# Pseudoinverse of the landmark attention: squaring only the residual, and applying its factors to the landmark values

## The chip, the core and the metric

One core of one Trainium2 chip runs the whole kernel. The metric is device microseconds of one execution, from the first to the last instruction on that core and what lies around it; a median of three runs is given. PE is TensorE (PEld its weight loads), DVE VectorE, ACT ScalarE, POOL GpSimd, SP SyncE.

## What is computed

The input is x of shape 4 x 32 x 32 x 256 in float32: four samples of 1024 tokens with 256 channels. Three layers follow one another: a self-attention with 32 features (here the conv layer), a Nystrom attention with 8 heads and 128 landmarks, and a mixture of 16 experts with two of them for each token.

```
x = conv_attention(x)                       # softmax(theta phi^T) g, W_out, added to x
t = t + nystrom(layernorm(t))
t = t + experts(layernorm(t))               # top 2 of 16, gelu between W1 and W2

def nystrom(x):                             # 8 heads of 32, m = 128 landmarks
    q, k, v = heads(x @ w_qkv.T);  q = q * SCALE
    q_l, k_l = means of q, k over runs of 8 tokens
    kernel_1 = softmax(q   @ k_l.T)         # 1024 x 128
    kernel_2 = softmax(q_l @ k_l.T)         # 128 x 128
    kernel_3 = softmax(q_l @ k.T)           # 128 x 1024
    attn = kernel_1 @ (pinv(kernel_2) @ (kernel_3 @ v))
    return attn @ w_out.T + b_out

def pinv(A):
    Ak = A.T / (n1 * ninf)                  # largest column and row sums
    for _ in range(6):
        Ak = Ak @ (2 I - A @ Ak)
    return Ak
```

With the residual R = I - A0 A (A0 the start), six rounds of this give (I + R^32) (I + R^16) ... (I + R) A0, or the same factors in another order, since all of them are powers of one matrix.

## The kernel before

It is written by hand in engine blocks: each engine has its own program in its own order, and semaphores connect them. The order of work is the order of the lines in these programs; no scheduler changes it. Samples run one after the other (`for i in range(B)`), and parts of the neighbouring samples are woven in. The experts come after the last sample, from about 620 us on. NT = 8 is the number of 128-row units of a sample and the number of heads; GH = 4 heads form one of NG = 2 groups. UNITS count through a sample: 0 to NT-1 are the conv attention, NT to 2NT-1 the landmark heads (stage 2), 2NT to 3NT-1 the 128-row units of kernel_1 (stage 3).

Stage 2 runs in slots s = 0 to 8 (PE's loop at L1120). In a slot PE closes the head before the last (`finish`, L935), turns the probabilities of one head (`turn_probs`, eight transpositions, L729), computes the scores of the next head (`scores`, L839), the values of the head before (`values`, L917: two rounds for each half of four column groups of 32), and then pieces of the pseudoinverse (`inverse_piece`). DVE scales the closed head into `W_sb` (`L1916`, `L1918`), takes maxima (`maxima`, L1470), copies the values (`out_t`, L1615) and evacuates the pieces. ACT takes the exponentials (L1327) and copies the turned probabilities (L1340). POOL writes routing cells of the sample before, one after an exponential or a turned copy (`write_in_heads`, L464).

The pieces of the inverse before the change: the matrix pair [R | X] lies in `RX`, X starting as the landmark kernel. A power piece multiplies R by the pair in one matmul of 256 columns a head (L1112); DVE copies the new R (L1876) and adds the second half to X (L1877). Five such rounds fill slots 2 to 6 and a part of slot 7, and a last one without the square (L1116) stands in slots 7 and 8. After this X is the sum over all powers.

Behind the slots PE forms the last queries (`queries`, L766) and the head values: X of each head times `W_sb` (`head_values`, L1155), which DVE scales into `Y_sb` (L1943). In stage 3 PE turns the probabilities of a unit, computes the scores two units ahead (L845), turns the inverses of the row sums (L729 from `inv_spread`), takes values (L922) and closes (L938); ACT has eight exponentials for each unit (L1332). DVE's `inverses` (L1604) gives the reciprocals of the row sums, from which POOL spreads `inv_spread` (`spread_inverses`, L517); the last two writes of cells stand on POOL's queue behind the first two of these, and in the last sample the gathering of the cells (L479) behind them. The loads of the expert weights that SP issues at L613 wait for the head values of the last sample.

## Time and profile before

| | us |
|---|---|
| median of 3 runs | 940.1 |
| the three runs | 941.2, 940.1, 939.8 |
| span of the profiled execution | 942.1 |
| the profiled execution's own time | not given beside its span |
| PE busy | 880.9 (93%) |
| DVE busy | 542.3 (58%) |
| ACT busy | 439.4 (47%) |
| POOL busy | 368.2 (39%) |
| mean granted TensorE clock | 0.989 |

Shares are of the span. The samples start one after the other at distances of some 150 us, and stages of one sample look alike in the next, so that the first sample stands for the others; the last differs, as the routing of tokens is woven into its slots on DVE. A row of a timeline gives the start in us, the duration, the engine, the line, the operation with its output and inputs, how many instructions the row sums up, and in brackets the idle time of the engine ahead of it and what ended it. Durations of matmuls in a row overlap the next row, so the time from start to start says what a step takes. The trace counts a float32 matmul in two parts: x16 in the slot's values are eight matmuls.

### The profile page before, as it was taken

What the parts mean: (1) busy time and instruction counts of PE and PEld (TensorE: products, weight loads), DVE (VectorE), ACT (ScalarE), POOL (GpSimd) and SP (SyncE); (2) the same over time, 40 slices, a digit from 0 to 9 for tenths busy, and PEclk for the clock granted to TensorE, in tenths of its full rate; (3) what the DMA queues carried; (4) which work ended last, traced back from release to release, by engine and by line L of the source; (5) the groups of instructions that cost most, each with busy time, mean ns of one, the idle gap of its engine ahead of it and who ended that gap; (6) DMA issues with size and microseconds to landing.
All of it is one profiled execution on the core that took longest, in us unless ns stands there. A gap on an engine that the chain in (4) does not pass through costs nothing.

```text
span 942.1 us, 21048 instructions
## 1 busy us (share of the span) xinstructions
PE 880.9 (93%) x6733; PEld 684.5 (73%) x6734; DVE 542.3 (58%) x1585; ACT 439.4 (47%) x981; POOL 368.2 (39%) x457
## 2 busy tenths in 40 slices
PE   8999989989999999999999999889999999999994
PEld 6666767565767666676756676678999999899983
DVE  4777747788757688674878785744652222222221
ACT  3624376623349543347662435844444444444440
POOL 3240003161313133222313122354776666666764
PEclk9999999999999999999999999989999999999997
DMA  4100000300000300000042005296544443343330
GB/s 123 47 0 2 1 2 34 102 1 2 1 1 5 109 25 1 2 1 2 34 146 90 2 1 152 77 329 164 77 72 76 67 67 57 58 65 63 59 54 3
DMA packets 49771, 51.23 MB, mean 54 GB/s; under 512 B 12832, under 2 KB 42912, under 8 KB 49696
## 3 DMA queue, kind: packets, MB, share of 16 engines
q0 software_dynamic: 16768, 19.01, 12.8%
q1 hardware_dynamic: 30608, 31.11, 10.4%
q8 instruction: 44, 0.72, 0.3%
q10 hardware_dynamic: 2320, 0.14, 0.2%
q14 instruction: 31, 0.25, 0.1%
HBM read 33.13 MB, written 19.06 MB: 55 GB/s over the span
## 4 chain that ended last, share of the span: by engine, by line
PE 69%; DVE 12%; issue 6%; DMA 6%; ACT 2%; POOL 2%; SPq 1%; ACTq 0%; POOLq 0%; DVEq 0%
PE PS L1212 12%; PE PS L1223 11%; PE PS L729 11%; PE PS L1112 8%; PE PS L766 6%; DVE neg_max L1470 3%; PE PS L839 3%; PE PS L845 3%; PE PS L938 3%; PE PS L917 2%; PE PS L834 2%; DMA low<-rows_scratch,token_of 2%; DMA out_dram<-low,row_of 2%; PE PS L1037 1%; PE PS L922 1%
## 5 line engine op out<-in xcount | busy, mean ns | idle before, releaser
L1470 DVE TENSOR_REDUCE neg_max<-PS 128x1 f32<-128x1024 f32 (+1 forms) x96 | 117.3, 1222 | 75.2 <-PE PS L845 34.6
L1212 PE MATMUL PS<-low 128*128 128x128 f32 x1264 | 155.8, 277 | 0.0
L2095 DVE TENSOR_SCALAR low<-PS,slot_gate 128x256 f32<-128x256 f32 x79 | 38.2, 484 | 197.4 <-PE PS L1223 125.8
L1212 PEld LDWEIGHTS PS<-low 128*128 128x128 f32 x1264 | 149.3, 194 | 0.2
L1223 PE MATMUL PS<-arena,low 128*128 x632 | 149.3, 379 | 0.0
L729 PE MATMUL PS<-ident,arena 128*128 128x128 f32 x1008 | 133.7, 277 | 10.1 <-ACT arena L1340 8.6
L729 PEld LDWEIGHTS PS<-ident,arena 128*128 128x128 f32 x1008 | 115.6, 144 | 31.4 <-issue 22.7
L1340 ACT COPY arena<-PS 128x1024 f32<-128x1024 f32 x96 | 98.4, 1025 | 84.4 <-PE PS L729 84.4
L1223 PEld LDWEIGHTS PS<-arena,low 128*128 128x128 f32 x632 | 114.1, 190 | 12.3
L1408 ACT ACTIVATE low<-PS 128x512 f32<-128x512 f32 x79 | 47.2, 597 | 157.3 <-PE PS L1212 157.3
L1327 ACT ACTIVATE arena<-PS,neg_max 128x1024 f32<-128x1024 f32 x64 | 71.4, 1115 | 88.7 <-DVE neg_max L1470 87.3
L464 POOL DMA_INDIRECT cells_scratch<-pick_no,place_i x48 | 46.7, 974 | 141.9 <-DVE place_i L1688 59.7
L566 POOL DMA_INDIRECT out_dram<-low,row_of x47 | 74.4, 1584 | 52.3 <-SPq L711 32.0
L1332 ACT ACTIVATE arena<-PS,neg_max 128x128 f32<-128x128 f32 x256 | 90.4, 398 | 7.4 <-DVE neg_max L1470 7.4
L1399 ACT COPY low<-arena 128x1024 f32 x79 | 82.6, 1046 | 17.9 <-issue 17.7
L485 POOL DMA_INDIRECT low<-rows_scratch,token_of x79 | 79.6, 1008 | 23.6 <-issue 19.0
L451 POOL TENSOR_SCALAR aggr<-aggr 128x1 f32<-128x1 f32 x64 | 15.1, 236 | 160.0 <-DVE aggr L1627 96.7
L1112 PE MATMUL PS<-arena 128*128 128x256 f32 x320 | 74.4, 386 | 0.0
L517 POOL COPY inv_spread<-head_inv 128x128 f32<-128x128 f32 x64 | 17.9, 308 | 130.6 <-DVE head_inv L1604 130.5
L1112 PEld LDWEIGHTS PS<-arena 128*128 128x128 f32 x320 | 59.1, 190 | 11.2 <-issue 4.0
L766 PE MATMUL PS<-arena,low 128*128 128x512 f32 x128 | 61.6, 604 | 4.9 <-DVE arena L1879 2.6
L564 POOL DMA_INDIRECT out_dram<-low,row_of x32 | 51.5, 1609 | 34.8 <-SPq L711 11.1
(279 smaller groups left out, 1374.4 us busy)
## 6 DMA issues: line engine op xcount, KB each, us to landing
arena<-in_L_ffn_W_dram SPq DMA_DIRECT2D x32, 512.0 KB, 7.9
out_dram<-t SPq DMA_DIRECT2D x4, 1024.0 KB, 9.2
arena<-in_x_dram SPq DMA_DIRECT2D x3, 1024.0 KB, 6.4
rows_scratch<-arena SPq DMA_DIRECT2D x4, 512.0 KB, 3.3
rows_scratch<-arena SPq DMA_DIRECT2D x8, 256.0 KB, 2.7
low<-rows_scratch,token_of POOLq DMA_INDIRECT x79, 3.0
out_dram<-low,row_of POOLq DMA_INDIRECT x79, 3.8
arena<-in_x_dram SPq DMA_DIRECT2D x2, 512.0 KB, 4.7
```

The lines of the kernel that those rows point to most:

```text
L485: pool.indirect_dma_start(xg[:, n % 4, :], None, rows, bass.IndirectOffsetOnAxis(ap=token_of[:, n:n + 1], axis=0)).then_inc(xg_loaded[n % ...
L566: ins = pool.indirect_dma_start(out_rows, to, y_sb[:, n % 4, :], None, bounds_check=last_row, oob_is_err=False, compute_op=ALU.add)
L729: mm = pe.transpose(PS[0:s.shape[1], dst_bank, n * P:n * P + s.shape[0]], s, ident[0:s.shape[0], 0:s.shape[0]])
L766: mm = pe.matmul(PS[0:m, bank, :], w[c], src[:, c, half * 512:half * 512 + 512], start=c == 0, stop=c == KC - 1)
L1112: mm = pe.matmul(bank[:, o:o + 2 * M], RX[:, g, h, 0, :], RX[:, g, h].rearrange("p r m -> p (r m)"), start=True, stop=True)
L1212: mm = pe.matmul(PS[:, 2 + p, hc * P:(hc + 1) * P], w1_now[:, p, c * H + hc * P:c * H + (hc + 1) * P], xgT[:, p, c, :], start=c == 0, stop ...
L1223: mm = pe.matmul(PS[:, 6 + p, 0:D], hT[:, p, c, :], w2_sb[:, bass.ds(e * (HC * D) + c * D, D)], start=c == 0, stop=c == HC - 1)
L1327: act.activation(Pm[:, u % 2, :], src, ACT.Exp, bias=neg_max[:, u % 2, 0:1], accum_out=row_sum[:, u % NT:u % NT + 1]).then_inc(s_exp, 1)
L1332: ins = act.activation(Pm[:, u % 2, o:o + M], src[:, o:o + M], ACT.Exp, bias=neg_max[:, u % 2, h:h + 1], accum_out=head_sum[:, u % 2, h:h ...
L1340: act.copy(PT[:, u % 2, :], PS[:, 2:4, :].rearrange("p b n -> p (b n)")).then_inc(t_act, 1)
L1399: act.copy(w1_now[:, p, :], w1_sb[:, bass.ds(e * (KC * H), KC * H)]).then_inc(w1_staged, 1)
L1470: dve.tensor_reduce(dst, src, AX.X, ALU.max, negate=True).then_inc(s_max, 1)
```

## The change

The pair [R | X] is gone. The landmark kernel A stays as it is (`A_sb`), and R and its five squares are kept in six tiles (`R_pow`; four of them in the new tile `later_powers`). A piece of the inverse squares one power for a group of four heads with one matmul of 128 columns for each head (L1125 of the changed kernel), and DVE copies the whole group at once (L1922, 128x512). X is never formed. Its six factors are applied to the landmark values instead: W becomes W + R_k W for k = 0 to 5, for teams of four heads.

One such step is `factor` on PE (L1138: four matmuls, in each the 32 columns of one head's W as weights and its power moving, in four column groups of one bank), `factor_out` on DVE (L1927: a copy to `Z_turned`), `factor_turned` on PE (L1145: one transposition) and `factor_added` on DVE (L1933: added to four heads of `W_sb`). Team 0 has two steps in each of the slots 5, 6 and 7. Team 1 has its six behind slot 8, with pieces of the following work between them (the list `between`); the head values follow, and the scores of unit 2NT+3 behind these. The scores of unit 2NT+1 move from slot 7 to slot 8. On DVE the maxima of units 2NT+1 and 2NT+2 and the first `inverses` stand between the steps of team 1, the maxima of 2NT+3 behind the scaling of the head values.

The diff, cut to its core:

```diff
-        RX = part(6, 2).rearrange("p (g h r m) -> p g h r m", g=NG, h=GH, r=2)
+        by_head = lambda ap: ap.rearrange("p (g h m) -> p g h m", g=NG, h=GH)
+        A_sb = by_head(part(6))
+        later_powers = sb("later_powers", [P, PINV_ITERS - 2, HEADS * M])
+        R_pow = [by_head(part(7)), by_head(part(23))] + [by_head(later_powers[:, k, :]) for k in range(PINV_ITERS - 2)]
...
+        Z_turned = low[:, 4880:4880 + P]
...
-        slot_pieces.update({h: pieces[POWERS + 4 * (h - 2):POWERS + 4 * (h - 1)] for h in range(2, NT)})
+        slot_pieces.update({k + 2: pieces[POWERS + NG * k:POWERS + NG * (k + 1)] for k in range(PINV_ITERS - 1)})
...
+        TEAM = GH
+        TEAMS = HEADS // TEAM
+        TEAM_BANK = (1, 0)
+        FACTOR_OPS = 2 * PINV_ITERS
+        team_factors = {s: (2 * (s - 5), 2 * (s - 5) + 1) for s in range(5, NT)}
...
+                    elif c == 0 and k == 2:
+                        pe.wait_ge(factor_read, i * TEAMS * FACTOR_OPS + FACTOR_OPS)
...
-                    elif p < PINV_ITERS - 1:
-
-                        for h in (2 * pair, 2 * pair + 1):
-                            o = (h % 2) * 2 * M
-                            mm = pe.matmul(bank[:, o:o + 2 * M], RX[:, g, h, 0, :], RX[:, g, h].rearrange("p r m -> p (r m)"),
-                                           start=True, stop=True)
                     else:
+
                         for h in range(GH):
-                            mm = pe.matmul(bank[:, h * M:(h + 1) * M], RX[:, g, h, 0, :], RX[:, g, h, 1, :], start=True, stop=True)
+                            mm = pe.matmul(bank[:, h * M:(h + 1) * M], R_pow[p][:, g, h, :], R_pow[p][:, g, h, :], start=True, stop=True)
                     mm.then_inc(pinv_mm, 1)
 
+                def factor(q, k):
+
+                    before = (i * TEAMS + q) * FACTOR_OPS + 2 * k
+                    if k == 0:
+                        pe.wait_ge(pr_used, i * UNITS + NT + TEAM * (q + 1))
+                    else:
+                        pe.wait_ge(factor_read, before)
+                    pe.wait_ge(pinv_ev, i * n_pieces + (piece_no[(k - 1, NG - 1)] if k else POWERS))
+                    for j in range(TEAM):
+                        n = PLACE[TEAM * q + j]
+                        mm = pe.matmul(PS[HD * j:HD * j + HD, TEAM_BANK[q], 0:M], W_sb[:, TEAM * q + j, :],
+                                       R_pow[k][:, n // GH, n % GH, :], start=True, stop=True, tile_position=(0, HD * j))
+                    mm.then_inc(factor_mm, 1)
+
+                def factor_turned(q, k):
+
+                    pe.wait_ge(factor_read, (i * TEAMS + q) * FACTOR_OPS + 2 * k + 1)
+                    pe.transpose(PS[:, TEAM_BANK[q], P:2 * P], Z_turned, ident[:]).then_inc(factor_mm, 1)
...
                 for s in range(NT + 1):
                     mine = slot_pieces.get(s, [])
                     if s >= 2:
                         finish(NT + s - 2)
+                    if s in team_factors:
+                        factor(0, team_factors[s][0])
                     for k in range(2):
                         if s < NT:
                             turn_probs(NT + s, k)
+                    if s in team_factors:
+                        factor_turned(0, team_factors[s][0])
                     if s == NT - 1:
                         pe.wait_ge(q_ready, i * 4 + 2)
                     for k in range(2):
                         if s < NT:
 
                             scores(NT + s + 1, k)
+                    if s in team_factors:
+                        factor(0, team_factors[s][1])
                     if s == 1:
                         bulk_done(15)
+                    if s == NT:
+                        for k in range(2):
+                            scores(2 * NT + 1, k)
                     if 1 <= s <= NT:
                         values(NT + s - 1)
-                    if s == NT - 1:
-                        for k in range(2):
-                            scores(2 * NT + 1, k)
-                    if s == NT:
-                        inverse_piece(*pieces[-1])
                     if s == 0:
                         queries(0)
-                    for piece in mine[0:2] if s < NT - 1 else mine[0:1]:
-                        inverse_piece(*piece)
+                        for piece in mine[0:2]:
+                            inverse_piece(*piece)
+                    else:
+                        for piece in mine[0:1]:
+                            inverse_piece(*piece)
                     if s == 1:
                         queries(1)
-                    for piece in mine[2:]:
+                    if s in team_factors:
+                        factor_turned(0, team_factors[s][1])
+                    for piece in mine[2 if s == 0 else 1:]:
                         inverse_piece(*piece)
 
                 def head_values(hs):
-                    pe.wait_ge(pr_used, i * UNITS + NT + hs[-1] + 1)
+                    pe.wait_ge(factor_read, (i + 1) * TEAMS * FACTOR_OPS)
                     for h in hs:
                         n = PLACE[h]
-                        mm = pe.matmul(PS[:, 0, n * HD:(n + 1) * HD], RX[:, n // GH, n % GH, 1, :], W_sb[:, h, :],
+                        mm = pe.matmul(PS[:, 0, n * HD:(n + 1) * HD], A_sb[:, n // GH, n % GH, :], W_sb[:, h, :],
                                        start=True, stop=True)
                     return mm
 
                 finish(2 * NT - 1)
-                queries(2)
+                between = [lambda: query_part(2, 0), lambda: query_part(2, 1),
+                           lambda: turn_probs(2 * NT, 0), lambda: turn_probs(2 * NT, 1),
+                           lambda: scores(2 * NT + 2, 0), lambda: scores(2 * NT + 2, 1),
+                           lambda: query_part(3, 0), lambda: query_part(3, 1),
+                           lambda: turn_probs(2 * NT + 1, 0), lambda: turn_probs(2 * NT + 1, 1)]
+                for k in range(PINV_ITERS):
+                    factor(1, k)
+                    for work in between[2 * k:2 * k + 1]:
+                        work()
+                    factor_turned(1, k)
+                    for work in between[2 * k + 1:2 * k + 2]:
+                        work()
                 head_values(range(HEADS)).then_inc(y_head_mm, 1)
+                for k in range(2):
+                    scores(2 * NT + 3, k)
                 for s in range(NT + 2):
-                    if s < NT:
+                    if 2 <= s < NT:
                         for k in range(2):
                             turn_probs(2 * NT + s, k)
                     for k in range(2):
-                        if s + 2 < NT:
+                        if 2 <= s and s + 2 < NT:
                             scores(2 * NT + s + 2, k)
...
-                    elif p < PINV_ITERS - 1:
-                        src = bank.rearrange("p (h r m) -> p h r m", r=2, m=M)
-                        mine = RX[:, g, 2 * pair:2 * pair + 2]
-                        dve.tensor_copy(mine[:, :, 0, :], src[:, :, 0, :])
-                        done(dve.tensor_tensor(mine[:, :, 1, :], src[:, :, 1, :], mine[:, :, 1, :], ALU.add))
                     else:
-                        done(dve.tensor_tensor(RX[:, g, :, 1, :], heads(bank), RX[:, g, :, 1, :], ALU.add))
+                        done(dve.tensor_copy(R_pow[p + 1][:, g], heads(bank)))
+
+                def factor_out(q, k):
+
+                    dve.wait_ge(factor_mm, (i * TEAMS + q) * FACTOR_OPS + 2 * k + 1)
+                    dve.tensor_copy(Z_turned, PS[:, TEAM_BANK[q], 0:P]).then_inc(factor_read, 1)
+
+                def factor_added(q, k):
+
+                    dve.wait_ge(factor_mm, (i * TEAMS + q) * FACTOR_OPS + 2 * k + 2)
+                    mine = W_sb[:, TEAM * q:TEAM * (q + 1), :]
+                    dve.tensor_tensor(mine, PS[:, TEAM_BANK[q], P:2 * P].rearrange("p (h d) -> p h d", d=HD), mine,
+                                      ALU.add).then_inc(factor_read, 1)
...
+                        head_sums(s - 2)
                     mine = slot_pieces.get(s, [])
+                    if s in team_factors:
+                        factor_out(0, team_factors[s][0])
+                        factor_added(0, team_factors[s][0])
                     if s < NT:
                         maxima(NT + s + 1)
+                    if s in team_factors:
+                        factor_out(0, team_factors[s][1])
                     if 1 <= s <= NT:
                         out_t(NT + s - 1)
-                    if s == NT - 1:
-                        maxima(2 * NT + 1)
-                        mine = mine[0:1]
-                    if s == NT:
-                        inverse_piece(*pieces[-1])
-                    for piece in mine:
+                    first = 2 if s == 0 else 1
+                    for piece in mine[0:first]:
+                        inverse_piece(*piece)
+                    if s in team_factors:
+                        factor_added(0, team_factors[s][1])
+                    for piece in mine[first:]:
                         inverse_piece(*piece)
                     if i >= 1:
                         early_steps(s)
+                for k in range(PINV_ITERS):
+                    factor_out(1, k)
+                    if k == 0:
+                        maxima(2 * NT + 1)
+                    factor_added(1, k)
+                    if k == 3:
+                        inverses(0)
+                        maxima(2 * NT + 2)
...
-                        inverses(0)
...
-                    if s + 2 < NT:
+                    if 1 <= s and s + 2 < NT:
```

How it moves instructions, at three places. In the orders a row gives the line, the operation, output and input tiles and the size, and how many in turn. First PE in one slot of stage 2 (`arena` holds R and the probabilities, `low` holds W and `Z_turned`). Before:

```order
L935 MATMUL PS<-stacked_ident,low 128x32
L729 MATMUL PS<-ident,arena 128x128 x8
L839 MATMUL PS<-arena,low 128x512
L839 MATMUL PS<-arena,q_lm_turned 128x512
L917 MATMUL PS<-arena 32x128 x8
L1112 MATMUL PS<-arena 128x256 x8
```

The same engine in slot 6 of the changed kernel:

```order
L944 MATMUL PS<-stacked_ident,low 128x32
L1138 MATMUL PS<-later_powers,low 32x128 x4
L738 MATMUL PS<-ident,arena 128x128 x8
L1145 MATMUL PS<-ident,low 128x128
L848 MATMUL PS<-arena,low 128x512
L848 MATMUL PS<-arena,q_lm_turned 128x512
L1138 MATMUL PS<-later_powers,low 32x128 x4
L926 MATMUL PS<-arena 32x128 x8
L1125 MATMUL PS<-later_powers 128x128 x4
L1145 MATMUL PS<-ident,low 128x128
L1125 MATMUL PS<-later_powers 128x128 x4
```

The powers have half the columns, a factor stands ahead of the turns and another ahead of the values, and each has its transposition behind the work that follows. Slots 2 to 4 have the powers alone, slot 7 the factors alone.

Second PE at the end of stage 2 and the begin of stage 3, before:

```order
L935 MATMUL PS<-stacked_ident,low 128x32
L917 MATMUL PS<-arena 32x128 x8
L1116 MATMUL PS<-arena 128x128 x4
L935 MATMUL PS<-stacked_ident,low 128x32
L766 MATMUL PS<-arena,low 128x512 x2
L1155 MATMUL PS<-low,arena 128x32 x8
L729 MATMUL PS<-ident,arena 128x128 x8
L845 MATMUL PS<-arena 128x256 x4
L766 MATMUL PS<-arena,low 128x512 x2
```

The last steps of the same stretch now (the rows ahead of them are four more steps with a piece of queries, turns or scores behind each matmul of theirs):

```order
L1138 MATMUL PS<-later_powers,low 32x128 x4
L738 MATMUL PS<-ident,arena 128x128 x4
L1145 MATMUL PS<-ident,low 128x128
L738 MATMUL PS<-ident,arena 128x128 x4
L1138 MATMUL PS<-later_powers,low 32x128 x4
L1145 MATMUL PS<-ident,low 128x128
L1191 MATMUL PS<-low,arena 128x32 x8
L854 MATMUL PS<-arena 128x256 x4
```

The head values (L1155 before, L1191 now) stand behind all six steps, and the scores of unit 2NT+3 (L854) behind them; before, these were the fourth scores of the stage, behind the head values too, with the second turns.

Third DVE at the same place, before (L1943 scales the head values, L1604 are the first reciprocals):

```order
L1879 TENSOR_TENSOR arena<-PS,arena 128x4x128
L1916 RECIPROCAL row_inv<-row_sum 128x1
L1918 TENSOR_SCALAR low<-PS,row_inv 128x32
L1943 TENSOR_TENSOR low<-PS,small 128x256
L1604 RECIPROCAL head_inv<-head_sum 128x8
L1470 TENSOR_REDUCE neg_max<-PS 128x8
```

And now:

```order
L1927 COPY low<-PS 128x128
L1933 TENSOR_TENSOR low<-PS,low 128x128
L1652 RECIPROCAL head_inv<-head_sum 128x8
L1518 TENSOR_REDUCE neg_max<-PS 128x8
L1927 COPY low<-PS 128x128
L1933 TENSOR_TENSOR low<-PS,low 128x128
L1927 COPY low<-PS 128x128
L1933 TENSOR_TENSOR low<-PS,low 128x128
L2014 TENSOR_TENSOR low<-PS,small 128x256
L1656 COPY arena<-PS 128x256
L1652 RECIPROCAL head_inv<-head_sum 128x8
L1518 TENSOR_REDUCE neg_max<-PS 128x8
```

The first reciprocals and the maxima of unit 2NT+2 are now ahead of the scaling of the head values; the second reciprocals and the maxima of unit 2NT+3 are behind it.

## Rows read from the trace of the kernel before

**Rows 1.** The page: chain that ended last, shares of the span by line.

```profile
PE PS L1212 12%; PE PS L1223 11%; PE PS L729 11%; PE PS L1112 8%; PE PS L766 6%; DVE neg_max L1470 3%; PE PS L839 3%; PE PS L845 3%; PE PS L938 3%; PE PS L917 2%; PE PS L834 2%; DMA low<-rows_scratch,token_of 2%; DMA out_dram<-low,row_of 2%; PE PS L1037 1%; PE PS L922 1%
```

**Rows 2.** Timeline of PE, slot 6 of sample 0: start us, us, engine line.

```profile
108.27 0.30 PE L935 MATMUL PS<-stacked_ident,low 128*128 128x32 f32 x2
108.41 1.07 PE L729 MATMUL PS<-ident,arena 128*128 128x128 f32 x8
109.41 0.69 PE L839 MATMUL PS<-arena,low 32*128 32x512 f32 x1
...
110.47 0.65 PE L917 MATMUL PS<-arena 128*32 128x128 f32 x16
111.04 3.72 PE L1112 MATMUL PS<-arena 128*128 128x256 f32 x16
114.60 0.30 PE L935 MATMUL PS<-stacked_ident,low 128*128 128x32 f32 x2
```

**Rows 3.** Timeline of DVE and ACT in the same slot.

```profile
110.58 1.23 DVE L1470 TENSOR_REDUCE neg_max<-PS 128x1 f32<-128x1024 f32 x1 [1.00 <-PE PS L839]
...
111.84 1.11 ACT L1327 ACTIVATE arena<-PS,neg_max 128x1024 f32<-128x1024 f32 x1 [1.32 <-DVE neg_max L1470]
```

**Rows 4.** Timeline of PE and DVE, end of stage 2 of sample 0.

```profile
118.44 1.16 PE L1116 MATMUL PS<-arena 128*128 128x128 f32 x8
119.43 0.31 PE L935 MATMUL PS<-stacked_ident,low 128*128 128x32 f32 x2
...
120.30 0.15 DVE L1916 RECIPROCAL row_inv<-row_sum 128x1 f32<-128x1 f32 x1
120.48 0.25 DVE L1918 TENSOR_SCALAR low<-PS,row_inv 128x32 f32<-128x32 f32 x1
120.88 0.64 PE L917 MATMUL PS<-arena 128*32 128x128 f32 x16 [1.14 <-DVE low L1918]
...
123.40 1.98 PE L766 MATMUL PS<-arena,low 128*128 128x512 f32 x4 [0.64 <-DVE arena L1879]
125.22 1.87 PE L1155 MATMUL PS<-low,arena 128*128 128x32 f32 x16
```

**Rows 5.** Windows: us, then busy (x) of PE, PEld, DVE, ACT, POOL, PEclk, DMA, GB/s.

```profile
131.50:153.50 22.00, 20.62 (x218) 15.52 (x216) 15.37 (x41) 22.00 (x103) 6.55 (x20) 1.00 0.01 2
...
543.51:544.66 1.15, 1.15 (x8) 0.40 (x5) 1.01 (x9) 0.78 (x1) 0.00 (x0) 1.00 0.00 0
569.89:570.93 1.04, 1.04 (x12) 0.79 (x9) 0.97 (x5) 0.67 (x1) 0.00 (x0) 1.00 0.00 0
```

**Rows 6.** Timeline of ACT: first exponential of unit 2NT+3, sample 0.

```profile
135.14 0.44 ACT L1332 ACTIVATE arena<-PS,neg_max 128x128 f32<-128x128 f32 x1
```

**Rows 7.** Groups by line, DVE: busy us, mean ns, idle before.

```profile
L1458 DVE COPY arena<-PS 128x512 f32<-128x512 f32 x40 | 27.0, 682 | 8.9 <-PE PS L729 4.4 <-PE PS L766 2.8 <-PE PS L1037 1.7
L1615 DVE COPY low<-PS 128x128 f32<-128x128 f32 x64 | 18.0, 281 | 4.0 <-PE PS L917 3.6
```

**Rows 8.** Timeline of PE, SP and POOL, last sample, from slot 8 on.

```profile
574.15 0.31 PE L935 MATMUL PS<-stacked_ident,low 128*128 128x32 f32 x2
...
581.84 0.37 SPq L613 DMA_DIRECT2D arena<-in_L_ffn_W_dram  x1
...
586.54 0.52 POOL L517 COPY inv_spread<-head_inv 128x128 f32<-128x128 f32 x2 [2.44 <-DVE head_inv L1604]
...
597.77 0.44 PE L729 MATMUL PS<-ident,inv_spread 128*128 128x128 f32 x2 [1.16 <-POOL inv_spread L517]
```

**Rows 9.** Chain of waits up to 597.77 in order of time: start, us, what.

```profile
587.22 8.16 DMA cells_scratch<-pick_no,place_i
```

**Rows 10.** Windows, columns as in rows 5: two at 340.90, one in sample 0.

```profile
340.90:344.30 3.40, 1.31 (x19) 0.77 (x20) 3.19 (x11) 2.11 (x3) 0.47 (x2) 1.00 0.00 0
344.30:347.70 3.40, 3.40 (x25) 2.59 (x26) 3.04 (x11) 1.01 (x1) 2.66 (x5) 0.50 0.00 0
119.40:123.40 4.00, 2.22 (x31) 1.83 (x30) 2.34 (x7) 4.00 (x25) 0.00 (x0) 1.00 0.01 4
```

76 lines of the change are left out of this document (38 added, 38 removed).

## The prediction

> **What bounds the kernel now.** I read three views. The chain of work that ended last [rows 1] puts the powers of the pseudoinverse (L1112) at 8% and the turning of probabilities at 11%, all on PE: PE is what a shorter inverse relieves, if it is late there. The timeline of one landmark slot [rows 2] says so: the slot runs from 108.27 to 114.60, 6.33 us, PE without a gap: closing of the head before .14, turns 1.00, scores 1.06, values .57, powers 3.56. Beside it DVE takes the maxima 1.23 and ACT the exponentials 1.11, which started after 1.32 idle [rows 3]: both have room. Third, behind the last slot [rows 4] PE waits 1.14 and .64 on DVE, and from 131.50 to 153.50 ACT is busy 22.00 of 22.00 us [rows 5]. So slots 2 to 7 are PE's; stage 3 is ACT's and starts when its queue of exponentials can run, for unit 2NT+3 at 135.14 [rows 6], 15.71 after slot 8 begins at 119.43 [rows 4].
>
> **What goes.** A slot's powers shrink from 256 columns to 128. 16 entries took 3.56, .2225 each, so 128 columns cost .111; eight such entries stand at .99 (118.44 to 119.43 [rows 4]). A slot's 16 then cost 1.78 to 1.98; I take 1.88. Over five slots PE loses 8.4, and 2.0 more with the two last steps. DVE's adds of X go too, but they lay beside PE. Before, slots 2 to 7 take 5 x 6.33 + 4.83 = 36.48.
>
> **What limits slots 2 to 4 then.** PE needs .14 + 1.00 + 1.06 + .57 + 1.88 = 4.65. The softmax loop needs turns 1.00, from scores to maxima 1.17, maxima to exponentials 1.26, exponentials 1.11 and a hand-over back to PE of .15 (the scaling ends at 120.73, PE starts at 120.88 [rows 3, 4]): 4.69. So 4.69, and more PE saving would buy nothing.
>
> **What comes in.** A factor is four column matmuls of 128: no row shows it alone. It is half of the values' .57, .29 below; .35 above, when two rounds of .111 carry the whole .13 by which the values exceed four rounds (.57 - .445). I take .35 where the mode changes for it alone, .22 where the values follow directly. The copy of its result costs .28, as the 128x128 copy of the values does [rows 7], and the add alike. The copy of a power of 128x512 costs .68 [rows 7]. The Trainium skill (TensorEngine Tiling (Array Packing), Tiling Modes) says that changing the tiling mode drains TensorE, which speaks against 24 more switches in each sample; the values' .13 beyond their rounds agrees. With .29 in place of .35 the sum would fall by at most 12 x .06 = .7 in a sample.
>
> Team 0 goes into slots 5 to 7. In slot 5 its first factor stands ahead of the turns and needs the head closed in that same slot: DVE first ends slot 4's copy of a power (.8), then reciprocal .18, scaling .25, hand-over .15: 1.38. All PE work queues behind it. Then .35, turns with a transposition 1.11, scores 1.06, factor .22, values .57, powers .99, transposition .11, powers .89: 6.68. Slot 6 has its power, so only the transposition waits, for DVE's .8 + .43 + .28 and the hand-over: scores start at 1.78, the same rest is 3.84: 5.62. Slot 7 has no powers; scores end at 2.84, maxima at 4.19, copy .28, hand-over: 4.65. Sum 3 x 4.69 + 6.68 + 5.62 + 4.65 = 31.02: **slots gain 5.46**.
>
> Team 1 runs behind slot 8, one step after the other. A bare step is factor .35 and start of DVE .07, copy .28, hand-over .15, transposition .31 to its end (as the closing's .30 [rows 2]), add .28, hand-over .15: 1.6. The first factor needs head 7: values at 1.45 as before, closed at 2.55, scaled, so 3.2. Six bare steps are 9.7; the maxima (1.23) set between copy and add of the first add .74; the second maxima with its reciprocal (1.42), and pieces of PE work of some .5 (query halves by 1.82 / 4 of [rows 4], turns and scores halved from [rows 2]), overrun their covers by 1.2. So 11.6, and the head values begin at 14.8. These 1.8 [rows 4], scores 1.06, the turning of the inverses .31, its copy .42 (256 columns, between the .28 and the .68 of [rows 7]), reciprocal .18 and maxima 1.23 put the exponentials of unit 2NT+3 at 19.82 instead of 15.71: **4.11 lost**, and as ACT is full from there on, the whole stage is later. The three units ahead do start in good time, which ACT can't use: it has nothing else until then.
>
> So samples 0 to 2 gain 5.46 - 4.11 = 1.35 each, 4.05.
>
> **Last sample.** There DVE routes tokens in the slots: pieces of 1.15 to 1.04, 4.15 in four, of which the first and the last are shown [rows 5]. Before, these slots are 1.36 longer than sample 0's; with PE's cover gone I lay .32 + .54 + .59 + 1.04 = 2.49 of the pieces past the end of DVE's free time, 1.13 more, so the gain is 4.33. Behind slot 8 (574.15) POOL spreads the inverses, then writes cells at 587.22, 13.07 on, which land 8.16 later; everything behind, PE at 597.77 after 1.16 idle, hangs on that landing [rows 8, 9]. The spreading now follows the reciprocal behind the head values: 18.59, POOL's start .11 and .68 from spreading to write as at 586.54, 19.38. The write is 19.38 - 13.07 - 4.33 = 1.98 later. Its landing lies beside expert weights; I leave 8.16. Bounds: the landing shortens until it does not bind, 4.11 - 4.33 = -.22; or it does, +2.0. I take **+2.0**, as the row shows PE waiting for it.
>
> **Sum.** -4.05 + 2.0 = -2.05. The profiled execution took 942.1 by its span (nothing given around it), 2.0 above the median of 940.1; 942.1 - 2.05 = 940.05, and moved by that 2.0, 938.05.
>
> **Rivals.** *Short hand-overs* (.22): ACT starts .03 behind DVE's maxima (110.58 + 1.23, 111.84 [rows 3]), so a hand-over of .06 instead of .15 is open, and a factor of .29. Slots 2 to 4 fall to PE's 4.65 (.12), slots 5 to 7 lose a hand-over and two times .06 each (.63), six factors .36, the last step's two bare hand-overs .18: 1.29 in a sample, 5.2; cells that don't bind give 2.2 more: 930.6.
> *Cells land only with the expert weights* (.12): the weights are issued at 581.84 [rows 8] behind the head values, 7.7 after slot 8 began; now at 16.7. If the landing keeps its place behind them, it is 9.0 - 4.33 = 4.7 later instead of 2.0: 940.7.
> *Hand-overs of .30* (.12): one each in six slots (.9) and five behind slot 8 (.75): 1.65 in a sample, 6.6: 944.7, slower. For it: a step has four changes of engine. The same page of the Trainium skill (Performance Considerations, PSUM Bottleneck) says that tiling speeds TensorE but not the emptying of PSUM; the copy of .28 with no tiling in it [rows 7] agrees.
> *The clock falls* (.10): from 340.90, PE was busy 1.31 of 3.40 us, and the next 3.40 ran at .50, the lower of the two levels, 1.2 GHz; at 2.22 of 4.00 it stayed at 1.00 [rows 10]. The serial steps leave PE busy some 2.3 of 3.4 us at the emptiest. A stretch of 3.4 at half clock loses 1.7; in each sample 6.8: 944.9, slower. It decides from 1.35 a sample on, where the gain is used up. Against it: 2.22 of 4.00 is emptier than 2.3 of 3.4.
> *The halving is not there* (.02): a matmul of 128 columns lasts as long as one of 256, so the slots take some 39.2 instead of 31.0, 32.8 in four samples: about 970. The .99 of eight speaks against it.
>
> **How the numbers follow.** The forecast has .42; its own range is 935.5 to 940.5, from the factor's and the powers' bounds. A measurement of this kernel can tell 0.2%, 1.9 us: below 938.2 is faster. Faster: .22 and two thirds of the forecast, .28. Same: the rest .14 and the .12 of the cells. Slower: .10 + .12 + .02. Range 930.5 to 945.0: what it leaves out is half of the first rival, the .02 and the tails.
>
> **What would show it.** Slots 2 to 4 at 4.7 with exponentials that no longer idle long; the first factor of slot 5 preceded by about 1.2 idle on DVE's scaling; six steps of 1.6 to 2.4 behind slot 8; unit 2NT+3's exponentials 19.8 after slot 8's start; the last write of cells 19.4 after it. Wrong would be: slots at 4.3 or at 5, steps under 1.4 or over 2.2 on average, a clock below 1.00 between the steps, or unit 2NT+3 no longer the one for which ACT waits.

## The result and the profile after

The changed kernel takes 950.39 us (median of 4 runs, 948.86 to 953.08), 940.14 before: ratio 1.0107, interval 1.009 to 1.0124. It is slower by 10 us; I had forecast 938.05 and a range of 930.5 to 945.0. The profiled execution spans 951.3 us, 9.2 more than the one of before; it is the longest of its four. Of its page, the first lines and the granted clock:

```profile
span 951.3 us, 21800 instructions
...
PE 884.4 (93%) x7101; PEld 676.0 (71%) x7102; DVE 527.1 (55%) x1553; ACT 440.0 (46%) x981; POOL 368.0 (39%) x457
...
PEclk9999979999898999997999999989999999999997
```

PE is busy 3.5 us longer, although a sample asks less of it: the clock has four slices under 9 in the part of the samples, where it had none before. Where the 9.2 lie is read from the starts of the head closings (L935, now L944), in us:

| | slots 2 to 7 before | now | slot 8 to the next sample's slot 2, before | now |
|---|---|---|---|---|
| sample 0 | 36.49 | 30.95 | 114.42 | 121.59 |
| sample 1 | 36.49 | 37.95 | 115.08 | 119.91 |
| sample 2 | 36.49 | 30.95 | 114.41 | 121.16 |
| sample 3 | 37.85 | 33.55 | 367.94 (to the end) | 373.34 |

The slots of samples 0 and 2 gain 5.54. Sample 1 gains nothing, and behind slot 8 each sample loses more than the 4.11 I had counted. First the slots. PE in slots 4 and 5 of sample 0 (the timeline that answers to [rows 2]):

```profile
91.28 0.31 PE L944 MATMUL PS<-stacked_ident,low 128*128 128x32 f32 x2
91.45 1.09 PE L738 MATMUL PS<-ident,arena 128*128 128x128 f32 x8
...
94.11 2.05 PE L1125 MATMUL PS<-later_powers 128*128 128x128 f32 x16
95.99 0.31 PE L944 MATMUL PS<-stacked_ident,low 128*128 128x32 f32 x2
97.30 0.43 PE L1138 MATMUL PS<-arena,low 128*32 128x128 f32 x8 [1.00 <-DVE low L1972]
97.65 1.09 PE L738 MATMUL PS<-ident,arena 128*128 128x128 f32 x8
...
99.84 0.42 PE L1138 MATMUL PS<-arena,low 128*32 128x128 f32 x8
100.08 0.62 PE L926 MATMUL PS<-arena 128*32 128x128 f32 x16
...
102.63 0.31 PE L944 MATMUL PS<-stacked_ident,low 128*128 128x32 f32 x2
```

Slot 4 takes 4.71 and its powers 1.88 (94.11 to 95.99); slot 5 takes 6.64, with the 1.00 of waiting for the scaling. A factor costs .35 ahead of the turns and .24 ahead of the values. Then the end of team 1, and the first exponential of unit 2NT+3 (timelines of PE and ACT; before: [rows 4, 6]):

```profile
126.03 0.43 PE L1138 MATMUL PS<-later_powers,low 128*32 128x128 f32 x8
126.87 0.33 PE L1145 MATMUL PS<-ident,low 128*128 128x128 f32 x1 [0.41 <-DVE low L1927]
127.58 2.81 PE L1191 MATMUL PS<-low,arena 128*128 128x32 f32 x16 [0.38 <-DVE low L1933]
130.32 2.08 PE L854 MATMUL PS<-arena 64*128 64x256 f32 x8
...
134.72 0.37 ACT L1380 ACTIVATE arena<-PS,neg_max 128x128 f32<-128x128 f32 x1 [5.81 <-DVE neg_max L1518]
```

The head values begin 14.73 behind slot 8 (112.85); I had 14.8. But they last 2.74 instead of the 1.8 that I had counted, the scores behind them 2.0 instead of 1.06, and the exponentials come at 21.86 instead of 19.82. The windows say why (columns as in [rows 5]):

```profile
116.14:127.58 11.44, 10.65 (x86) 5.20 (x86) 5.64 (x15) 7.36 (x34) 0.52 (x2) 1.00 0.01 1
125.10:128.51 3.41, 2.61 (x26) 1.76 (x24) 1.04 (x4) 3.40 (x17) 0.00 (x0) 1.00 0.02 5
128.51:138.75 10.24, 9.63 (x54) 7.06 (x53) 2.91 (x7) 4.20 (x18) 1.06 (x4) 0.50 0.00 1
...
244.57:247.98 3.41, 1.26 (x5) 0.84 (x6) 2.68 (x5) 1.21 (x2) 0.00 (x0) 1.00 0.00 0
247.98:254.80 6.82, 6.82 (x38) 4.57 (x38) 1.74 (x5) 2.22 (x3) 2.24 (x3) 0.50 0.01 0
```

From 128.51 on the granted clock is .50, 1.2 GHz, for 10.24 us, right where PE alone holds the stage. Samples 1 and 2 have the like at 288.94 (6.83 us) and 439.12 (10.24 us). Sample 3 has not: behind the same last step, busy 2.61 of 3.41 us with the same two waits, its clock stays at 1.00 there and unit 2NT+3 starts at 19.83. The last two windows belong to the other loss, in slots 3 and 4 of sample 1, which take 7.67 and 8.76 instead of 4.72. PE and DVE there:

```profile
241.93 1.83 PE L1125 MATMUL PS<-arena 128*128 128x128 f32 x14
244.97 0.69 PE L1125 MATMUL PS<-arena 128*128 128x128 f32 x2 [1.21 <-issue]
246.78 0.41 PE L944 MATMUL PS<-stacked_ident,low 128*128 128x32 f32 x2 [1.11 <-DVE low L1663]
...
240.10 0.25 DVE L1972 TENSOR_SCALAR low<-PS,row_inv 128x32 f32<-128x32 f32 x1
245.30 1.23 DVE L1518 TENSOR_REDUCE neg_max<-PS 128x1 f32<-128x1024 f32 x1 [4.94 <-remote]
```

The scores that DVE waits for ended at 241.4, yet it takes them up at 245.30. (In the brackets, `issue` is idle time in which the engine waited for nothing that the profile shows; `remote` is a wait whose end the profile puts down to no instruction of the core.) The signal of these scores, a semaphore event of the trace, comes at 245.28, 3.9 behind their end; in the slot before it came .03 behind. PE, too, pauses in the middle of a group that waits for nothing. I call this the stop. It costs 2.96 in its slot, and the next slot is 4.05 longer: some .9 of that is the late start of its turns, which wait for the delayed exponentials, and some 3.2 the low clock behind.

In the last sample the final write of cells goes out at 597.43, 19.46 behind slot 8 (577.97; forecast 19.4), and lands after 6.48, not 8.16:

```profile
597.43 6.48 DMA cells_scratch<-pick_no,place_i
```

So it lands 25.94 behind slot 8, against 21.23 before (13.07 and 8.16 [rows 9]). With the 4.30 that the slots gain, the landing is .4 later in the sample and not the 2.0 of the forecast.

### The profile page after: what moved, and what is told of

Same layout as the page of the kernel before. It is cut to its first block, busy times and chain, and to the rows that moved or that the text cites. A ratio compares the mean times of both kernels' runs of the same rounds, so it can differ in the third digit from the quotient of the medians.

```text
span 951.3 us, 21800 instructions
## 1 busy us (share of the span) xinstructions
PE 884.4 (93%) x7101; PEld 676.0 (71%) x7102; DVE 527.1 (55%) x1553; ACT 440.0 (46%) x981; POOL 368.0 (39%) x457
## 3 DMA queue, kind: packets, MB, share of 16 engines
q1 hardware_dynamic: 30608, 31.11, 10.1%
## 4 chain that ended last, share of the span: by engine, by line
PE 70%; DVE 13%; issue 7%; DMA 4%; POOL 2%; SPq 1%; ACT 1%; another core or an unknown queue 1%; ACTq 0%; POOLq 0%; DVEq 0%
PE PS L1260 12%; PE PS L738 12%; PE PS L1271 12%; PE PS L775 4%; PE PS L1125 4%; PE PS L854 4%; PE PS L848 3%; DVE neg_max L1518 3%; PE PS L947 3%; PE PS L986 2%; PE PS L843 2%; PE PS L926 2%; PE PS L1138 2%; PE PS L931 2%; DMA out_dram<-low,row_of 2%
## 5 line engine op out<-in xcount | busy, mean ns | idle before, releaser
L738 PE MATMUL PS<-ident,arena 128*128 128x128 f32 x1008 | 138.7, 282 | 5.5 <-ACT arena L1388 3.3
L1341 ACT ACTIVATE arena<-PS 128x512 f32<-128x512 f32 x40 | 23.8, 595 | 73.0 <-PE PS L775 43.9
L1380 ACT ACTIVATION_READ_ACCUMULATOR arena<-PS,neg_max 128x1 f32 x256 | 55.9, 218 | 0.0
L854 PE MATMUL PS<-arena 64*128 64x256 f32 x256 | 42.0, 447 | 0.0
```

The lines of the kernel that those rows point to most:

```text
L738: mm = pe.transpose(PS[0:s.shape[1], dst_bank, n * P:n * P + s.shape[0]], s, ident[0:s.shape[0], 0:s.shape[0]])
L854: mm = pe.matmul(PS[:, b + a, k * D:(k + 1) * D], qT[rows, k, t * P:(t + 1) * P], kl_bd[rows, k, a * D:(a + 1) * D], start=True, stop=True ...
L1380: ins = act.activation(Pm[:, u % 2, o:o + M], src[:, o:o + M], ACT.Exp, bias=neg_max[:, u % 2, h:h + 1], accum_out=head_sum[:, u % 2, h:h ...
```

## The experiments

Ratios are to the kernel before on the same chip, with 95% intervals. "Unit 2NT+3" is the start of its exponentials behind slot 8 in sample 0: 15.70 before, 21.86 in the changed kernel. Where a slot is given, it is from one closing to the next in the profiled execution.

### Does thin PE work behind slot 8 bring the clock down?

**Filled last step.** Two blocks of four transpositions of the identity into a free bank, in the last step of team 1:

```diff
                    for work in between[2 * k:2 * k + 1]:
                        work()
+                   if k == PINV_ITERS - 1:
+                       awake(6, 1)
                    factor_turned(1, k)
                    for work in between[2 * k + 1:2 * k + 2]:
                        work()
+                   if k == PINV_ITERS - 1:
+                       awake(6, 1)
                head_values(range(HEADS)).then_inc(y_head_mm, 1)
```

> Two blocks of four transpositions of the identity, about .5 us each, are put into the last step of team 1, where PE waits .41 and .38. Nothing depends on them. Theory (the granted clock falls because PE does little in the last step and the head values, and this costs 2.2 to 3.9 in each of samples 0 to 2): the clock stays at 1.00 from 12 to 27 us behind slot 8 in all four samples, the eighth unit's exponentials start at 34.5 behind slot 8 instead of 38.65, 37.0 and 38.6, and the kernel takes 8 to 10 less, 941 to 943. Rival (the loss is the serial team alone, the clock is granted down for another reason): the low stretches stay, the stage is later by the .2 of added work, 950 to 952. Rival 2 (the head values' narrow matmuls alone bring the clock down): the low stretches stay too, but begin with the head values.

Measured: 942.87, ratio 1.0006 [.9988, 1.0024]. Unit 2NT+3 at 19.83 in all four samples, the last unit at 34.70 in samples 0 to 2, no low clock behind slot 8 before the experts begin. Windows of this kernel at the place:

```profile
125.30:128.71 3.41, 3.41 (x33) 2.57 (x32) 1.06 (x4) 3.39 (x17) 0.00 (x0) 1.00 0.02 5
128.71:138.95 10.24, 9.40 (x96) 6.83 (x99) 5.62 (x13) 6.46 (x32) 1.60 (x6) 1.00 0.01 2
```

And its timelines of PE (head values, scores) and ACT:

```profile
127.80 1.97 PE L1191 MATMUL PS<-low,arena 128*128 128x32 f32 x16
129.70 1.13 PE L854 MATMUL PS<-arena 64*128 64x256 f32 x8
...
132.90 0.37 ACT L1384 ACTIVATE arena<-PS,neg_max 128x128 f32<-128x128 f32 x1 [3.78 <-DVE neg_max L1522]
```

Work that nobody needs takes the whole loss of 1.1% away: the cause is the clock, and it hangs on what PE does in the last step. From slot 8 to the next slot 2 the samples take 117.64, 117.61 and 117.28, so in the profiled executions the low clock had cost 3.95, 2.30 and 3.88, together 10.1. The stop is still there, in slots 5 and 6 of sample 1 (11.22 and 7.35).

The unfilled step does not bring the clock down every time. In the two profiles that have it unchanged (the changed kernel, and the one with DVE's code shifted, below) the clock fell right behind it in six of eight samples; in the three with the filled step (this one, "PE's code" and "Writes later") in none of twelve. The kernel before shows the same of its thin stretch of [rows 10]: sample 0 has it too, with the same waits, and keeps the clock there. Windows of sample 3 of the changed kernel, then of sample 0 of the kernel before:

```profile
590.22:593.63 3.41, 2.61 (x26) 1.76 (x24) 1.04 (x4) 3.41 (x17) 0.60 (x1) 1.00 0.01 0
593.63:603.87 10.24, 9.39 (x96) 6.83 (x99) 5.63 (x13) 6.46 (x33) 2.03 (x5) 1.00 0.78 277
...
190.01:193.41 3.40, 1.31 (x19) 0.77 (x20) 3.19 (x11) 2.11 (x3) 0.47 (x2) 1.00 0.01 2
193.41:196.81 3.40, 3.40 (x38) 2.73 (x39) 3.04 (x10) 1.15 (x2) 2.67 (x5) 1.00 0.02 5
```

What decides between two equal stretches, no run here shows.

**Bare step first.** The ten pieces each one step later:

```diff
-                   for work in between[2 * k:2 * k + 1]:
+                   for work in between[2 * k - 2:2 * k - 1] if k else []:
...
-                   for work in between[2 * k + 1:2 * k + 2]:
+                   for work in between[2 * k - 1:2 * k] if k else []:
```

(On DVE the first reciprocals and the maxima of 2NT+2 go one step later with them.)

> The ten pieces of work between team 1's steps are each moved one step later, so that the first step is the bare one and the last carries two turns. Theory (the bare last step next to the head values brings the clock down): no low stretch behind the head values, stage 3 begins as in the last sample, exponentials of unit 2NT+3 at 19.8 to 20.5, and the kernel takes 6 to 10 less, 941 to 945. Rival (any bare step does it): the clock falls behind the first step instead, about 5 to 8 behind slot 8, and the time stays at 948 to 952.

Measured: 953.66, ratio 1.0107 [1.0075, 1.0138]. The rival was right: the clock falls behind the first step, at 117.41. The timeline of PE there, where the second step waits 1.00 for DVE's add behind the maxima:

```profile
117.22 0.33 PE L1145 MATMUL PS<-ident,low 128*128 128x128 f32 x1 [0.41 <-DVE low L1927]
118.54 0.66 PE L1138 MATMUL PS<-arena,low 128*32 128x128 f32 x8 [1.00 <-DVE low L1933]
```

And the windows:

```profile
114.00:117.41 3.41, 2.17 (x33) 1.13 (x29) 1.16 (x5) 1.57 (x10) 0.00 (x0) 1.00 0.00 0
117.41:124.20 6.79, 5.79 (x25) 2.25 (x25) 1.95 (x5) 3.49 (x17) 0.00 (x0) 0.50 0.00 0
```

The other three samples have the like, 4 to 6 behind slot 8. So the head values are not needed for it: steps with nothing beside them are enough.

**One team.** The changed kernel without team 1's factors, the pieces between them in the same order; four heads get none of the six factors.

```diff
-        TEAMS = HEADS // TEAM
+        TEAMS = 1
...
-               for k in range(PINV_ITERS):
-                   factor(1, k)
...
+               for work in between:
+                   work()
+               pe.wait_ge(pr_used, i * UNITS + 2 * NT)
```

> The changed kernel with the factors of team 1 left out (four of the eight heads get no factors, so the pseudoinverse is not applied to them); the ten pieces of work that stood between them, the maxima and the rest keep their order. Theory (the serial steps of team 1 delay the head values by 4.1 and leave PE thin, which brings the clock down): exponentials of unit 2NT+3 at 15.7 to 16.5 behind slot 8, no low clock there, the last unit's at 30.5 to 31.5, and 7 to 8 less in each of samples 0 to 2 than the changed kernel: 922 to 930 with the stop in sample 1 as it is. Rival (the moved scores of 2NT+1 and the order of maxima hold the stage): unit 2NT+3 stays behind 18, and the time above 940.

Measured: 929.55, ratio .9854 [.9832, .9875]. Unit 2NT+3 at 15.52, the last at 30.39, no low clock there in samples 0 to 2, and the stop in slots 4 and 5 of sample 1 (8.42 and 11.01):

```profile
124.11 1.87 PE L1191 MATMUL PS<-low,arena 128*128 128x32 f32 x16
...
129.10 0.37 ACT L1376 ACTIVATE arena<-PS,neg_max 128x128 f32<-128x128 f32 x1 [1.38 <-DVE neg_max L1514]
```

With 15.52 here, 19.83 with the filled step and 21.86 in the changed kernel, the six serial steps cost 4.3 of the start of the stage and the clock 2.0 more. The moved scores and maxima cost nothing at this place: 15.52 is no later than the 15.70 of the kernel before.

### Can the serial steps be covered?

**Early scores.** The scores of 2NT+3 become the eleventh and twelfth piece, in the last step; on DVE the second reciprocals and the maxima of 2NT+3 go ahead of the scaling of the head values:

```diff
+                          lambda: scores(2 * NT + 3, 0), lambda: scores(2 * NT + 3, 1)]
...
+                   if k == PINV_ITERS - 1:
+                       inverses(1)
+                       maxima(2 * NT + 3)
```

> The scores of unit 2NT+3 move into the last step of team 1, ahead of the head values, and the second reciprocals with the maxima of that unit ahead of the scaling of the head values. Theory: the same two pieces of .5 us fill the last step with work that is wanted, so the clock stays at 1.00 as with the idle fillers, and exponentials of unit 2NT+3 start at about 16.8 behind slot 8, as soon as ACT has ended unit 2NT+2 and its copy; those of 2NT+4 at about 21.8, as PE then has head values, turns and scores in a row, against 27.42 now and 19.45 before. 10 to 16 less than the changed kernel: 934 to 940. Rival (the serial team is the loss and the clock is unrelated): unit 2NT+3 comes earlier, but the low stretch stays and unit 2NT+4 starts at 24 or later: 945 to 950.

Measured: 943.58, ratio 1.0016 [.9996, 1.0036]. Unit 2NT+3 at 16.44, and no low clock behind slot 8 of samples 0, 2 and 3; sample 1 has 3.41 of it at 291.50, 20 behind. Unit 2NT+4 only at 22.85, since its scores still lie behind the values, and the last unit at 34.09, .6 ahead of the filled step: the wait had moved on by one unit. The stop was long in this execution (slots 3 and 4 of sample 1 at 9.28 and 9.34).

**Early chain.** On top of it the turns of 2NT+2 and the scores of 2NT+4 go ahead of the first values, and on DVE the third reciprocals and the maxima of 2NT+4 ahead of the first copy of values:

```diff
-                    if 2 <= s < NT:
+                    if s == 0 or 3 <= s < NT:
                         for k in range(2):
-                            turn_probs(2 * NT + s, k)
+                            turn_probs(2 * NT + max(s, 2), k)
...
                         turn_inverses(s)
+                    if s == 0:
+                        pe.wait_ge(q_ready, i * 4 + 4)
+                        for k in range(2):
+                            scores(2 * NT + 4, k)
```

> On the kernel with the early scores of unit 2NT+3: the turns of unit 2NT+2 and the scores of 2NT+4 also go ahead of the first values of stage 3, and on DVE the third reciprocals and the maxima of 2NT+4 ahead of the first copies. Theory (behind the serial team the stage starts late by the order of PE's work, no more by the clock): exponentials of unit 2NT+4 at 21.3 behind slot 8 instead of 22.85, the last unit's at 32.5 instead of 34.1; with the earlier writes of cells 8 to 10 less in all: 933 to 936 beside 943 of the kernel before. Rival (head values and the serial steps themselves hold the stage): 2NT+4 stays at 22.5 to 23, and the time at 942 to 944.

Measured: 936.92, ratio .9959 [.9942, .9977]: faster than the kernel before and the changed one. Unit 2NT+4 at 20.82, better than expected; 2NT+5 at 26.42, and the last at 33.91, worse: the wait moved to the next unit once more.

**Later factor in slot 5.** In slot 5 the first factor goes behind the turns, its transposition behind the scores:

```diff
+                    late = s == 5
-                    if s in team_factors:
+                    if s in team_factors and not late:
                         factor(0, team_factors[s][0])
...
+                    if late:
+                        factor(0, team_factors[s][0])
...
+                    if late:
+                        factor_turned(0, team_factors[s][0])
```

> As the early chain, and in slot 5 the first factor of team 0 stands behind the turns, its transposition behind the scores, so that PE turns while DVE scales the head. Theory (slot 5's 6.64 holds about 1.0 of waiting for DVE's scaling): slot 5 takes 5.6 to 5.8 in samples 0 to 2, 3 to 4 less over the four samples than the early chain. Rival (the wait moves to the maxima, which then stand behind the later add): slot 5 at 6.4 or more, no gain.

Measured: 936.3, ratio .9947 [.9928, .9967]. Slot 5 takes 6.22, .42 less and not 1.0 (PE of sample 0):

```profile
96.32 0.31 PE L944 MATMUL PS<-stacked_ident,low 128*128 128x32 f32 x2
...
97.62 0.43 PE L1138 MATMUL PS<-arena,low 128*32 128x128 f32 x8
...
99.04 0.33 PE L1145 MATMUL PS<-ident,low 128*128 128x128 f32 x1
99.75 0.42 PE L1138 MATMUL PS<-arena,low 128*32 128x128 f32 x8 [0.39 <-DVE low L1939]
```

The wait of 1.00 is gone; .39 of it is back ahead of the second factor, which now waits for the add of the first, and an uncovered transposition adds some .2. Four times .42 is 1.7; the two intervals overlap, so only the rows show it.

### The stop in sample 1

**DVE's code.** 64 waits on a reached semaphore ahead of DVE's constants, so that its code lies 64 instructions further on:

```diff
+            for n in range(64):
+                dve.wait_ge(consts_ready, 2)
-            dve.wait_ge(consts_ready, 2)
```

> 64 waits on a semaphore that is long reached are put ahead of DVE's first constants; all that DVE does later lies 64 instructions further on in its code. Theory (in slot 3 of sample 1 DVE starts its maxima 3.9 us after the scores because an 8 KB load of its code, begun at 241.2, comes late): the load falls elsewhere, slots 3 and 4 of sample 1 take 4.7 each instead of 7.67 and 8.76, and the clock dip at 247.98 goes: 5 to 8 less, 942 to 945, unless the load meets another slot. Rival (DVE waits there for data, the routing of the sample before): slots 3 and 4 of sample 1 stay at 7.7 and 8.8, and the time at 950.

Measured: 946.63, ratio 1.0042 [1.0016, 1.0068]. Slots 3 and 4 are 4.72, but slot 5 is 12.91. No instruction load runs while DVE, ACT and PE wait there (248.8 to 252.3), so my theory of a late code load falls. The time came down from 1.0107 to 1.0042 of the kernel before, by about what the theory had said, but that was luck: of the 7.6 between the profiled executions 4.3 lie behind slot 8 of sample 0, where the clock stayed at 1.00 this time. That the filled step moved the stop to slot 5 too, without a shift in DVE's code, says the same.

**PE's code.** The same 64 waits at the head of PE's program, on the filled step:

> On the kernel with the filled last step: 64 waits on a semaphore that is long reached are put at the head of PE's program, so that all its code lies 64 instructions further on. Theory (the stop of PE in sample 1 comes from the loading of PE's code): the stop moves to another slot or goes, by 64 instructions, some two thirds of a slot. Rival (the writes of cells, or something at that time of the execution): the stop stays in slot 5 of sample 1, with 11.2 and 7.4 in slots 5 and 6. In both the time is 940 to 944.

Measured: 943.6, ratio 1.0031 [1.0017, 1.0045]; slot 5 of sample 1 at 12.11. The stop stays in slot 5, and DVE's wait begins 1.3 behind the slot's start there, 3.2 with the filled step alone. This run does not rule PE's code out by itself; the next does, since its PE program is that of the filled step.

**Writes later.** On the filled step, no cells are written in sample 1; those of sample 0 go out in sample 2, two at a time:

```diff
+                if i == 1:
+                    return
+                late = (0, 1) if i == 2 else (i - 1,)
...
-                    write_cells(i - 1, 2 * (s - 1))
+                    for j in late:
+                        write_cells(j, 2 * (s - 1))
```

> On the kernel with the filled last step: POOL writes no cells in sample 1; those of sample 0 go out in sample 2 beside those of sample 1, two at a time. Theory (the stop of PE's signals for 4 to 5 us in sample 1 comes with the first cells written to memory): slots 3 to 6 of sample 1 take 4.72, 4.72, 6.64, 5.61, with no stop and no low clock there, and the stop either is gone, 5 to 6 less, 937, or stands in sample 2. Rival (it has nothing to do with the writes): one slot of sample 1 is longer by 4 to 6 again, and the time stays at 943.

Measured: 948.7, ratio 1.0095 [1.0059, 1.0132]. Sample 1's slots are 4.66, 4.72, 4.72, 6.64, 5.60, 4.61, and sample 2 has the stop: slots 4, 5 and 6 at 9.21, 11.04 and 6.31. PE and DVE there show the same picture:

```profile
396.56 1.37 PE L1131 MATMUL PS<-later_powers 128*128 128x128 f32 x8 [3.04 <-issue]
...
397.27 1.23 DVE L1528 TENSOR_REDUCE neg_max<-PS 128x1 f32<-128x1024 f32 x1 [6.48 <-remote]
```

With PE's and DVE's programs as they were, the stop goes with the writes of cells.

**Spare writes.** On the later factor in slot 5, POOL also issues indirect writes of 128 words to memory that nobody reads: 14 in the slots of sample 0, or eight at the start of the program.

```diff
+                pool.indirect_dma_start(spare_dram[n], bass.IndirectOffsetOnAxis(ap=iota_i[:, 255:256], axis=0),
+                                        ones[:, 0:1], None).then_inc(spare_written, 16)
```

> On the kernel with the early chain and the later factor in slot 5: POOL also issues 14 indirect writes of 128 words into memory that nobody reads, in the slots of sample 0, at the places where later samples write cells. Theory (the stop of PE's signals comes with the first indirect writes of the execution, whichever they are): it stands in slots 3 to 5 of sample 0, 3 to 9 longer there, and sample 1's slots are 4.66, 4.72, 4.72, 6.22, 5.61, 4.61; the time is as before, 935 to 938. Rival (it comes with the first writes of real cells, or with what else is done in the sample after the first): sample 0's slots stay, sample 1 has the stop as in the kernel that this one is made from.

> The same kernel with eight such spare writes at the very beginning, from 4.5 us on, while POOL waits for weights and PE for its first input. Theory (first indirect writes): the stop falls in the first 25 us, where it is partly hidden, or is used up there: sample 1's slots have no long one, and the kernel takes 3 to 8 less than its parent: 929 to 934. Rival (the stop belongs to the sample after the first, or to the number of instructions that lie between): sample 1 has it again, 935 to 938.

Measured: 955.97, ratio 1.0133 [1.0109, 1.0157], and 949.63, ratio 1.0069 [1.0049, 1.0089]. With the writes in sample 0 its slots 5 and 6 take 9.12 and 18.32, with three stops (DVE); a fourth, of 5.04, follows behind slot 8:

```profile
104.16 0.29 DVE L1948 COPY low<-PS 128x128 f32<-128x128 f32 x1 [3.21 <-remote]
...
108.50 0.25 DVE L1993 TENSOR_SCALAR low<-PS,row_inv 128x32 f32<-128x32 f32 x1 [1.97 <-remote]
...
118.79 0.29 DVE L1954 TENSOR_TENSOR low<-PS,low 128x128 f32<-128x128 f32 x1 [9.84 <-remote]
```

Sample 1 has its stop besides (slot 5 at 11.82). With the writes at the start, slot 2 of sample 0 begins 6.9 later, and sample 1 has its stop too (8.59 and 8.64). The execution profiled there, 942.54, is the shortest of eight. Two of the eight took 1723.22 and 4019.5, with the granted clock at 1.00; they are in the median but not in the ratio, and why they took so long is not known. So both theories were half right: spare writes bring stops of their own, and don't use up the one of the cells.

**Pace.** On the later factor in slot 5, one write a slot in sample 1, the other seven added in sample 2; and the kernel before with its writes of sample 1 in pairs:

```diff
-                    write_cells(i - 1, 2 * (s - 1))
+                    if i >= 2:
+                        write_cells(i - 1, 2 * (s - 1))
...
+                    if i <= 2:
+                        write_cells(0, s - 1 if i == 1 else NT - 2 + s)
```

> On the kernel with the early chain and the later factor in slot 5: in sample 1 POOL writes cells once in a slot, behind the copy of the turned probabilities, instead of twice; the seven writes left over go out in sample 2 as third writes of its slots. Theory (the stop comes when the first writes of cells follow one another at the pace of the shorter slots, some 2.2 to 2.5 us; before the change it was 3.8 and 2.5, and there was no stop): the slots of sample 1 are 4.66, 4.72, 4.72, 6.22, 5.61, 4.61, no stop, and the time is 5 to 8 less than its parent's, 929 to 932 beside 941 before. Rival (the pace has no part; the first writes stop PE at any pace once PE has pauses in its slots): one or two slots of sample 1 are longer by 3 to 6 again, 935 to 938.

> The kernel before, with the writes of cells in sample 1 issued two at a time, behind the copy of the turned probabilities. Theory (pace): with 1.3 us between two writes a stop appears in the kernel before too, one of the slots of sample 1 takes 9 to 12 instead of 6.33, and the time rises by 3 to 7. Rival (the stop needs the slots of the changed kernel): all slots of sample 1 stay at 6.33, and the time at that of the kernel before.

Measured: 935.65, ratio .9945 [.9931, .9958], and 940.7, ratio .9998 [.9988, 1.0008]. At one write a slot sample 1 has no stop (4.66, 4.72, 4.72, 6.22, 5.61, 4.62), but sample 2, now with three a slot, has it in three waits of DVE, 1.26, 1.09 and 5.16 (7.49, 6.13 and 11.05 in slots 5 to 7); in sample 3 slot 5 takes 8.40 with a low clock at 552.68 and no such wait. The kernel before keeps 6.33 with writes 1.3 apart. So pace alone doesn't make the stop, and why the kernel before has none stays open.

## Why the prediction was wrong

**The slots** came as worked out: 4.66, 4.71, 4.72, 6.64, 5.60, 4.62 against 4.69 three times, 6.68, 5.62 and 4.65; the gain is 5.54 against 5.46, in the last sample 4.30 against 4.33. The factor's .35 and .24, and so the size I gave to the change of mode, held. The Trainium skill (TensorEngine Tiling (Array Packing), Tiling Modes) says that a change of mode drains TensorE; the .11 between a factor alone and one followed by the values agrees. Two sums of the working slip, by .03 and .1: slot 7's terms add up to 4.62, which is what it took, and six bare steps of 1.6 to 9.6.

**The serial steps** also came as worked out: head values at 14.73 against 14.8, unit 2NT+3 at 19.83 against 19.82 wherever the clock stays up. From there to the next sample's slot 2 some .9 comes back, which I had not looked for (117.64 in sample 0 of the filled step against 114.42, a loss of 3.2, not 4.11).

**The step that failed is the weighing of the clock.** The sum of the forecast has no term for it; I gave its fall .10, at 1.7 a sample, and held against it that PE had kept its clock in a stretch that was busy 2.22 of 4.00 [rows 10], emptier than the steps. Here PE was busy 2.61 of 3.41, with no wait over .41, and the clock fell. Busy time in one row does not say whether the clock holds: the stretch of 1.31 of 3.40 that I took as the case of a fall kept its clock in sample 0 of the same execution. The price was too small as well: the low clock lasted 6.83 and 10.24, not 3.4, and lay over the head values, scores and turns, where PE alone sets the end. It cost 3.95, 2.30 and 3.88, or 10.1 in three samples, where the rival had 6.8 in four. The Trainium skill (TensorE: Matmul & The Clock Gate, A second HAM failure mode: psum-queue depth-cycling) tells of a kernel whose short idle times between groups of matmuls made the clock swing between its two levels; the falls behind waits of .38 and .41 on DVE here agree with that.

**The stop was not among my cases.** It and the low clock behind it took 7.0 in sample 1 of the profiled execution (37.95 against 30.95). In every changed kernel profiled here it came in one sample, among the early writes of cells, and not in the samples after it. That it comes with indirect writes is shown by moving and by adding them; what in them holds up PE's signals, and why only in the kernels with the shorter slots, is not settled.

**The last sample**: the write of cells at 19.46 behind slot 8 against 19.4 was right, its landing 6.48 instead of the 8.16 that I had left, so the term of 2.0 measures .4. What this was worth at the end can't be read: from slot 8 to the end the kernel before took 367.94, the one with its writes in pairs 364.88.

Together: -5.54 twice, +1.46 and -4.30 in the slots, +7.17, +4.83, +6.75 and +5.40 behind them, and 1.05 less ahead of slot 2 of sample 0: +9.2, the difference of the spans. Without the 10.1 and the 7.0 the changed kernel would stand 8 us below the kernel before, by this sum; no run shows it. The early scores alone got nothing of it (1.0016), the early chain and the later factor in slot 5 got 4 to 5, with the stop still in them.

## What to carry to other kernels

Where a change replaces dense PE work by a chain of small steps between engines, ask first what the PE clock does right behind the chain, and what stands there: a fall costs most where PE alone holds the next stage (3.95 for 10.24 us of low clock here, .66 for 3.41 in sample 1 of the kernel before, 115.08 against 114.42). Pull work that the next stage needs into the steps, most of all the last one, and follow the wait from unit to unit, since it moves on. One stretch that kept its clock is no proof for another, nor even for the same one in the next sample.

## What the runs showed of the hardware that I had not expected

Eight transpositions of the identity, about 1 us of PE work in a sample, were worth 1% of the time, by keeping the granted clock at 1.00. Equal stretches of PE work, with the same waits, lost the clock in some samples and kept it in others: six of eight for the bare last step. And indirect writes by POOL went with stops in which PE's signals came late and DVE sat idle for 1.1 to 9.8 us at a time: in one sample, among the early writes of cells, in all changed kernels profiled here, and in sample 0 besides when spare writes were put there; in the kernel before not, with its writes as they were or in pairs.
